# All matmuls of the attention heads as 64-row halves, and the weight casts as eight transfers per head

**Profile.** How to read it: one execution, slowest core, us unless ns; L and a number is a source line. 1 busy time by engine, 2 the same in 40 slices (tenths; PEclk the granted TensorE clock), 3 DMA queues, 4 the chain that set the end, 5 groups by cost and what they waited for, 6 DMA issues and landing times.

```text
span 2431.9 us, 36182 instructions; the slowest of 8 cores (2428.9 to 2431.9 us)
## 1 busy us (share of the span) xinstructions
PE 2336.1 (96%) x12588; PEld 1063.9 (44%) x12834; DVE 1379.5 (57%) x1628; ACT 1027.5 (42%) x1139; POOL 347.0 (14%) x472
## 2 busy tenths in 40 slices
PE   5799998999999999999999999999999999999996
PEld 2344443444444444444444443444444444444443
DVE  7668663787778777877787776110233334443225
ACT  2462113666666666666666675000222221112003
POOL 2100001222112222222122210000111101111110
PEclk9999999999999999999999999999999999999998
DMA  9954521659698787969786021834677777778765
GB/s 149 170 93 85 98 53 20 83 81 116 93 106 107 91 114 85 117 85 120 98 99 90 10 70 64 181 147 164 194 222 235 199 219 217 225 227 278 230 208 194
DMA packets 88223, 330.66 MB, mean 136 GB/s; under 512 B 48112, under 2 KB 52208, under 8 KB 71152
## 3 DMA queue, kind: packets, MB, share of 16 engines
q0 software_dynamic: 42128, 176.28, 46.3%
q1 hardware_dynamic: 45920, 152.06, 19.0%
HBM read 429.07 MB, written 92.27 MB: 214 GB/s over the span
## 4 chain that ended last, share of the span: by engine, by line
PE 92%; DVE 4%; issue 2%; ACT 1%; DMA 1%; DVEq 0%; POOL 0%; ACTq 0%; POOLq 0%
PE MB L1252 35%; PE Qb L819 11%; PE SL L758 9%; PE PC L841 9%; PE UP L322 7%; PE SL L767 6%; PE KVb L798 5%; PE KVb L805 4%; PE KA L264 4%; DVE wtmp L445 1%; DMA wkva_b<-wkva 1%; PE LG L1277 1%; DVE ot L1479 1%; PE SL L850 1%; PE MB L1263 1%
## 5 line engine op out<-in xcount | busy, mean ns | idle before, releaser
L910 ACT ACTIVATE PT<-SL,negB 128x1024 bf16<-128x1024 f32 x512 | 569.6, 1113 | 343.4 <-PE SL L767 197.9
L1009 DVE TENSOR_TENSOR acc<-acc,PT 128x1024 f32<-128x1024 f32 x416 | 527.4, 1268 | 57.6 <-ACT PT L910 30.2
L1252 PE MATMUL MB<-wp,ln2T 128*128 128x512 bf16 x2004 | 449.7, 379 | 2.3
L1252 PE MATMUL MB<-wp,out_all 128*128 128x512 bf16 x2005 | 440.4, 379 | 2.2
L819 PE MATMUL Qb<-q_cT,wqb 128*128 128x512 bf16 x1062 | 302.1, 382 | 9.0 <-issue 4.6
L758 PE MATMUL SL<-q_nT,k_nT 128*128 128x512 bf16 x1021 | 303.9, 379 | 4.4 <-DVE negB L993 1.6
L1252 PEld LDWEIGHTS MB<-wp,out_all 128*128 128x128 bf16 x2048 | 200.1, 98 | 240.7 <-issue 0.3
L1252 PEld LDWEIGHTS MB<-wp,ln2T 128*128 128x128 bf16 x2048 | 200.0, 98 | 239.9
L841 PE MATMUL PC<-PT,v 128*128 128x512 bf16 x991 | 297.8, 379 | 6.1 <-DVE oc L1016 1.7
L1495 DVE BATCH_NORM_STATS2 stt<-ofh 128x6 f32<-128x512 bf16 x128 | 88.9, 694 | 333.7 <-ACT ofh L1379 326.4
L1379 ACT CAST ofh<-MB 128x512 bf16<-128x512 f32 x64 | 37.4, 585 | 336.5 <-PE MB L1252 333.6
(11 more groups left out here) (167 smaller groups left out, 1888.6 us busy)
## 6 DMA issues: line engine op xcount, KB each, us to landing
wp<-wo_s SPq DMA_DIRECT2D x32, 2048.0 KB, 8.9
wp<-wb_s SPq DMA_DIRECT2D x32, 2048.0 KB, 10.7
wo_s<-wo POOLq DMA_DIRECT2D x16, 2048.0 KB, 24.2
wb_s<-wbt POOLq DMA_DIRECT2D x16, 2048.0 KB, 23.8
wqb<-wqb POOLq DMA_DIRECT2D x16, 1152.0 KB, 18.1
xp<-xb POOLq DMA_DIRECT2D x64, 256.0 KB, 10.1
x_own<-xt POOLq DMA_DIRECT2D x24, 512.0 KB, 25.6
wqa<-wqa POOLq DMA_DIRECT2D x12, 1024.0 KB, 9.0
```

Of the source, the lines that this page charges most:

```text
L910: s.activation(out=PT[e % NPT], in_=SL[slot_of(r)][:], func=AF.Exp, bias=negB[h % 2], scale=CSCALE).then_inc(s_exp, 1)
L1009: v.tensor_tensor(out=acc_b if r == KT - 1 else acc_f, in0=acc_f, in1=PT[e % NPT], op=ALU.add).then_inc(s_add, 1)
L1252: inst = t.matmul(MB[tt][:], act, WP[wplace(pc)][:, k2, :], start=(k == 0), stop=(k == 31 and st < 2))
```

**Timings so far.**

- median of 3 executions: 2433.25 us
- profiled execution, time / span: 2433.45 us / 2431.9 us
- PE busy: 2336.1 us (96%)
- DVE busy: 1379.5 us (57%)
- ACT busy: 1027.5 us (42%)
- POOL busy: 347.0 us (14%)
- PE's share of the chain that ended last: 92%
- granted TensorE clock, mean of each core: 0.990 to 0.993

**Task.**

```
x = x + layernorm(attention(layernorm(x)))
x = x + layernorm(ffn(layernorm(x)))          # base product 4096x4096 + routed low-rank experts

# attention(h), for each batch entry of 2048 positions:
q_c = rmsnorm(h @ w_qa)                        # 1536 wide
q   = q_c @ w_qb          -> 32 heads of 128 (nope) + 64 (rope)
kv  = h @ w_kva           -> k_c (512) and one shared k_rope (64)
k_c = rmsnorm(k_c)
kst = k_c @ w_kvb         -> 32 heads of k_nope (128) + v (128)
rope rotates q_rope and k_rope by position
scores = ([q_nope, q_rope] . [k_nope, k_rope]) * 192 ** -0.5
out = softmax(scores) @ v, heads joined, @ w_o
```

**Patch.** In the heads every contraction of 128 rows is done as two of 64 rows, one on rows 0 to 63 and one on rows 64 to 127. The halves are ordered so that neighbours are on different rows and write different PSUM banks; the two halves that write one bank are kept apart by other work and a wait on a semaphore (the new `_a` and `_b` functions). A head is now eight rounds of two tiles. In each round, query halves (512 columns) alternate with key or value halves; for the values, one query half stands beside four 64-row matmuls of 128 columns. The values of two tiles are multiplied one round after their scores. The last round has an order of its own (`t_extra`), since it takes eight query pieces instead of four. While the last two heads run there are no queries to make, and there the keys and values stay 128-row matmuls. ScalarE, VectorE and GpSimd follow the new order of rounds. GpSimd issues each 2 MB cast as eight transfers of 256 KB, each after one more pair of exponentials, and the query weights as three transfers instead of one; the casts thus spread over all 32 heads.

```diff
@@ -724,12 +732,16 @@
 
 
 
-    USES = [f"S{r}" for r in range(0, 6)] + ["SUM"] + \
-        [f"S{r}" for r in range(6, 12)] + ["GUARD"] + \
-        [f"S{r}" for r in range(12, 16)]
-
-    QROUNDS = [6, 1, 1, 4, 2, 1, 2, 1, 1, 5, 4, 1, 3, 2, 2, 0]
-    QSTART = [sum(QROUNDS[:r]) for r in range(KT + 1)]
+    USES = [f"S{r}" for r in range(0, 4)] + ["SUM"] + \
+        [f"S{r}" for r in range(4, 14)] + ["GUARD"] + \
+        [f"S{r}" for r in range(14, 16)]
+
+    NR = KT // 2
+    QPIECE = [0, 4, 8, 12, 16, 20, 24, 32]
+    QEXTRA = 28
+    QOUT = (2, 5, 7)
+    RPARTS = (0, 1, 2, 4)
+    RSUM, RGUARD = 1, 6
     QCOL = [2 * ND, 2 * ND, 0, 0, ND, ND]
...
-    def t_nope(t, h, r, first):
-        for c in range(2):
+    def t_nope(t, h, r, i):
+        for g in range(2):
+            c = i ^ g
             inst = t.matmul(SL[slot_of(r)][:, c * 512:(c + 1) * 512],
-                            k_nT[h % 2][:, r * 128:(r + 1) * 128],
-                            q_nT[h // 2 % 2][h % 2][:, c * 512:(c + 1) * 512],
-                            start=first, stop=not first)
+                            k_nT[h % 2][64 * g:64 * g + 64, r * 128:(r + 1) * 128],
+                            q_nT[h // 2 % 2][h % 2][64 * g:64 * g + 64,
+                                                    c * 512:(c + 1) * 512],
+                            start=(i == 0), stop=(i == 1))
         return inst
 
-    def t_rope(t, h, r, first):
+    def t_rope(t, h, r):
         j = h % 2
         for c in range(2):
             inst = t.matmul(SL[slot_of(r)][:, c * 512:(c + 1) * 512],
                             krope2[64 * c:64 * c + 64, r * 128:(r + 1) * 128],
                             q_rT[h // 2 % 2][64 * c:64 * c + 64, j * 512:(j + 1) * 512],
-                            start=first, stop=not first)
+                            start=False, stop=False)
         return inst
 
-    def t_scores(t, h, r):
+    def t_scores_ready(t, h, r):
         p, j = divmod(h, 2)
         if r == 0:
             t.wait_ge(s_kve, 8 * h + 4)
@@ -778,14 +792,16 @@
             t.wait_ge(s_rope, p + 1)
             if h == 0:
                 t.wait_ge(s_neg, 1)
-        if r % 2 == 1:
-            t_nope(t, h, r, False).then_inc(s_sc, 1)
-            return
         t_slot_free(t, h, f"S{r}")
-        t_nope(t, h, r, True)
-        t_rope(t, h, r, False).then_inc(s_sc, 1)
-        t_slot_free(t, h, f"S{r + 1}")
-        t_rope(t, h, r + 1, True)
+
+    def t_scores_a(t, h, r):
+        t_scores_ready(t, h, r)
+        t_nope(t, h, r, 0)
+        t_rope(t, h, r).then_inc(s_shf, 1)
+
+    def t_scores_b(t, h, r):
+        t.wait_ge(s_shf, 16 * h + r + 1)
+        t_nope(t, h, r, 1).then_inc(s_sc, 1)
 
...
+    def t_guard_keys(t, g, first):
+        return t.matmul(SL[slot("GUARD")][:, 0:S // 8], ones128[64 * g:64 * g + 64, :],
+                        sq_k[64 * g:64 * g + 64, :], start=first, stop=not first)
+
+    def t_guard_queries(t, g, first):
+        return t.matmul(SL[slot("GUARD")][:, 512:512 + Q // 8],
+                        ones128[64 * g:64 * g + 64, :],
+                        sq_q[64 * g:64 * g + 64, :], start=first, stop=not first)
+
+    def t_guard_a(t, h):
+        t.wait_ge(s_sqk, h + 1)
+        t_slot_free(t, h - 1, "GUARD")
+        t_guard_keys(t, 0, True)
+        t_guard_queries(t, 1, True).then_inc(s_ghf, 1)
+
+    def t_guard_b(t, h):
+        t.wait_ge(s_ghf, h)
+        t_guard_queries(t, 0, False)
+        t_guard_keys(t, 1, False).then_inc(s_gmm, 1)
+
+    def t_value_half(t, h, r, g, c, start, stop):
+        return t.matmul(PC[:, c * 512:(c + 1) * 512],
+                        v_sb[h % 2][64 * g:64 * g + 64, r * 128:(r + 1) * 128],
+                        PT[(16 * h + r) % NPT][64 * g:64 * g + 64,
+                                               c * 512:(c + 1) * 512],
+                        start=start, stop=stop)
+
+    def t_values_ready(t, h, r):
+        t.wait_ge(s_exp, 16 * h + r + 2)
         if r == 0:
             t.wait_ge(s_kve, 8 * h + 8)
             if h >= 1:
                 t.wait_ge(s_pc, h)
-        for c in range(2):
-            inst = t.matmul(PC[:, c * 512:(c + 1) * 512],
-                            v_sb[h % 2][:, r * 128:(r + 1) * 128],
-                            PT[(16 * h + r) % NPT][:, c * 512:(c + 1) * 512],
-                            start=(r == 0), stop=(r == KT - 1))
+        else:
+            t.wait_ge(s_pv, 16 * h + r)
+
+    def t_values_a(t, h, r):
+        t_values_ready(t, h, r)
+        for kt in (r, r + 1):
+            for g in range(2):
+                inst = t_value_half(t, h, kt, g, g, kt == 0, False)
+        inst.then_inc(s_vhf, 1)
+
+    def t_values_b(t, h, r):
+        if r % 2 == 0:
+            t.wait_ge(s_vhf, 8 * h + r // 2 + 1)
+        for g in range(2):
+            inst = t_value_half(t, h, r, g, 1 - g, False, r == KT - 1)
         inst.then_inc(s_pv, 1)
 
     def t_sums(t, h):
@@ -850,6 +901,174 @@
             inst = t.matmul(SL[slot("SUM")][:, c * 512:(c + 1) * 512], ones128,
                             acc_b[:, c * 512:(c + 1) * 512], start=True, stop=True)
         inst.then_inc(s_sum, 1)
+
...
+    def t_kv_quarter(t, h, n, g, i):
+
+        p, j = divmod(h, 2)
+        rows = slice(64 * g, 64 * g + 64)
+        if n < 4:
+            inst = t.matmul(KVb[:], wkvb_b[p % 2][rows, i, j * 256:j * 256 + ND],
+                            k_cT[rows, i, n * 512:(n + 1) * 512],
+                            start=(g == 0 and i == 0), stop=(g == 1 and i == 3))
+        else:
+            kt = (n - 4) * 4 + i
+            for k in range(KVK):
+                inst = t.matmul(KVb[:, i * 128:(i + 1) * 128],
+                                k_cT[rows, k, kt * 128:(kt + 1) * 128],
+                                wkvb_b[p % 2][rows, k, j * 256 + ND:j * 256 + 256],
+                                start=(g == 0 and i == 0 and k == 0),
+                                stop=(g == 1 and i == 3 and k == KVK - 1),
+                                skip_group_check=True)
+        return inst
+
+    def t_query_half(t, p, m, g, first):
+        u, k = divmod(m, QRK)
+        c = u % 2
+        rows = slice(64 * g, 64 * g + 64)
+        return t.matmul(Qb[:], wqb_b[p % 2][rows, k, QCOL[u]:QCOL[u] + 128],
+                        q_cT[rows, k, c * 512:(c + 1) * 512],
+                        start=(k == 0 and first), stop=(k == QRK - 1 and not first))
+
+    def t_units_a(t, h, n, p, m, i0, i1):
+        if i0 == 0:
+            t.wait_ge(s_kve, 8 * h + n)
+            if m % QRK == 0:
+                t.wait_ge(s_que, 6 * p + m // QRK)
+        for i in range(i0, i1):
+            t_query_half(t, p, m + i, 1, True)
+            inst = t_kv_quarter(t, h, n, 0, i)
+        if i1 == 4:
+            inst.then_inc(s_uhf, 1)
+
+    def t_units_b(t, h, n, p, m, i0, i1):
+        if i0 == 0:
+            t.wait_ge(s_uhf, 8 * (h - 1) + n + 1)
+        for i in range(i0, i1):
+            inst = t_query_half(t, p, m + i, 0, False)
+            if i == 3 and (m + 4) % QRK == 0:
+                inst.then_inc(s_qu, 1)
+            inst = t_kv_quarter(t, h, n, 1, i)
+        if i1 == 4:
+            inst.then_inc(s_kvu, 1)
+
+    def t_extra(t, h, p, hv, u):
+
+        j = h % 2
+        m = 36 * j + QEXTRA
+        lo, hi = slice(0, 64), slice(64, 128)
+        c0, c1 = slice(0, 512), slice(512, 1024)
+        cr = slice(j * 512, (j + 1) * 512)
+        kn, qn, qr = k_nT[h % 2], q_nT[h // 2 % 2][j], q_rT[h // 2 % 2]
+        rb, ra = KT - 2, KT - 1
+        sb, sa = SL[slot_of(rb)], SL[slot_of(ra)]
+        kb, ka = slice(rb * 128, rb * 128 + 128), slice(ra * 128, ra * 128 + 128)
+        t_scores_ready(t, h, rb)
+        t_values_ready(t, hv, u)
+        t_query_half(t, p, m, 0, True)
+        t.matmul(sb[:, c1], kn[hi, kb], qn[hi, c1], start=True, stop=False)
+        t_query_half(t, p, m + 1, 0, True)
+        t.matmul(sb[:, c1], krope2[hi, kb], qr[hi, cr], start=False, stop=False)
+        t_query_half(t, p, m + 2, 0, True)
+        t_value_half(t, hv, u, 1, 1, False, False)
+        t_query_half(t, p, m + 3, 0, True)
+        t_value_half(t, hv, u + 1, 1, 1, False, False).then_inc(s_xhf, 1)
+        t.matmul(sb[:, c0], kn[lo, kb], qn[lo, c0], start=True, stop=False)
+        t_scores_ready(t, h, ra)
+        t.matmul(sa[:, c1], kn[hi, ka], qn[hi, c1], start=True, stop=False)
+        t.matmul(sb[:, c0], krope2[lo, kb], qr[lo, cr], start=False,
+                 stop=False).then_inc(s_shf, 1)
+        t.matmul(sa[:, c1], krope2[hi, ka], qr[hi, cr], start=False, stop=False)
+        t.wait_ge(s_xhf, h + 1)
+        t.matmul(sb[:, c1], kn[lo, kb], qn[lo, c1], start=False, stop=True)
+        t_query_half(t, p, m, 1, False)
+        t.matmul(sa[:, c0], kn[lo, ka], qn[lo, c0], start=True, stop=False)
+        t_query_half(t, p, m + 1, 1, False)
+        t.matmul(sa[:, c0], krope2[lo, ka], qr[lo, cr], start=False,
+                 stop=False).then_inc(s_shf, 1)
```

(204 more changed lines are left out.)

23 lines of the change are left out of this document (5 added, 18 removed).

**Estimate beforehand.** TensorE was taken to bound the heads, so distances between matmul starts count. From 2433 us, about 50 us of row changes go and about 7 us of waits and value halves return: 2390 us, range 2365 to 2445.

**Outcome.** New time over old: 0.9886, so faster.

The kernel after takes 2405.3 us (median; 2404.6 us at best) where the kernel before takes 2433.0 us: ratio 0.9886, 95% interval 0.9873 to 0.9900, that is 27.7 us or 1.1% less. In some executions the cores of one die had a lower granted clock (0.82 in one of the four here, 2843.3 us); the ratios leave these out. The page of the profiled execution has a span of 2402.5 us (core 0); the slowest core in its trace is core 4 with 2402.7 us.

The account below looks back on a forecast made before the run.

Parts of the forecast that it names:

- faster by over 2%: Whole kernel: outcome class of a time more than 2% below the kernel before, given chance 0.42.
- within 2%: Whole kernel: outcome class of a time within 2% of the kernel before, given chance 0.45.
- A change between 128 and 64 rows costs about 0.1 us: Heads, around the 256 rope groups: each change costs about 0.1 us, 256 x 0.21 or 53 us in all.
- A pair of halves costs what one full matmul did, and the value units lose nothing: Heads: paired halves on different rows take one full matmul's time; value units keep 0.22 us if row groups run freely.
- The rival: Value slots, 32 a head: 0.28 us each instead of 0.22, returning 60 us; slower by over 2% had chance 0.13.
- About 0.2 us a head for waits: Heads: allowance for waits between first and second halves and for the value halves, about 7 us in all.
- The last two heads keep some changes, about 3 us less gain: Last two heads: some row changes remain, leaving about 50 us to gain of the 53 us.
- The casts are not on the path: Heads: the casts were taken to be off the path, with no time added for them.
- a longer loop between scores and exponentials: All heads, in the slow case: stalls of the longer exponential-to-scores loop, 1 us a head, 30 us more.
- the slow case: Whole kernel: slower value slots (60 us) and loop stalls (30 us) give about 2473 us; slower by over 2% had chance 0.13.
- twice the instructions: TensorE in the heads: a cost of halving the matmuls that gives back some gain; no size of its own.

**Why the prediction was right in direction and how its sum came out.**

The forecast was 2390 us, range 2365 to 2445, with "faster by over 2%" and "within 2%" about even; measured were 2405.3 us, 27.7 us below the 2433.0 us of the kernel before. The direction was right, and so was the mechanism in heads 0 to 29. The sum was 15 us too low; the range of 80 us was wide enough to hold a miss in the last two heads.

The main cause of the outcome: TensorE bounds the heads, and it no longer drains between 128-row and 64-row matmuls. Changes of rows in the heads went from 512 to 16, and heads 0 to 29, of which each had 16, fell from 34.48 to 33.11 us: 41 us in all. Putting about 18 changes back into each of these heads, by making most value matmuls 128 rows high again, cost 3.07 us a head and 94 us in all; in that timeline each change takes 0.10 to 0.11 us, 1.8 to 1.9 us a head. The other 1.2 us a head are waits that the same edit brings: second halves that stand too near their first ones (0.9 us) and a longer wait for the query bank (0.3 us). The Trainium skill, "TensorEngine Tiling (Array Packing)", Key Properties, says that changing the tiling mode drains the engine; by that rule the changes cost and the halves do not, and these traces agree, at 0.1 us a change.

Point by point:

- Step: A change between 128 and 64 rows costs about 0.1 us. Verdict: right. In the kernel after, scores follow each other every 0.21 to 0.22 us through nope and rope alike, and the weight loads of the rope part are taken ahead again.
- Step: A pair of halves costs what one full matmul did, and the value units lose nothing. Verdict: right. A query half beside four 128-column key-value halves takes 0.22 us. The rival, that such units would run at 0.28 us for want of load and issue rate, did not happen. The Trainium skill, "TensorEngine Tiling (Array Packing)", Key Properties, says that different tiles can load weights and multiply in parallel. The trace agrees: both row groups start within 0.02 us of each other.
- Step: About 0.2 us a head for waits. Verdict: the term was too small. With 16 changes at 0.103 us gone, a head should fall to 32.83 us; it takes 33.11 us, 0.28 us more, 8.5 us in 30 heads instead of 6. Nearly half of it, 0.13 us, is one wait that comes twice in every other head: the first matmul of a query unit waits until VectorE has read the rope part of the last one from the same bank (in the timeline 0.36 us from the scores at 818.48 to the query half at 818.84, where VectorE's two instructions end at 818.70). That is a wait for a buffer, and not one between halves. Second halves cost when they stand too near their first ones, 0.1 to 0.3 us a place where the values were taken from between them; in heads 0 to 29 of the kernel as it is they are far enough apart. The rest of the 0.28 us was not broken down.
- Step: The last two heads keep some changes, about 3 us less gain. Verdict: this is the step that failed. It counted drains there and not the order of work. In those heads there are no queries to make, TensorE itself waits for exponentials (9.8 us in 17 waits in the kernel after), and what counts is how soon each exponential gets its scores. The new order puts a tile's second halves behind the next tile's first halves, and those wait for an exponential. Heads 30 and 31 went from 28.0 and 23.9 us to 34.8 and 29.1 us, 12.0 us lost. With nothing but the second halves put ahead of that wait in these two heads, the kernel took 2394.6 us, 10.7 us less, and the two heads 31.4 and 23.2 us. The forecast had named a longer loop between scores and exponentials, but for all heads and only as part of the slow case.
- Step: The casts are not on the path. Verdict: true of the kernel before, and of the kernel after only because they are spread. The doubled matmuls nearly double TensorE's 16 KB instruction loads in the heads, 57 to 107. With the halves kept and the casts issued as before, the kernel took 2458.3 us, 53 us more, and all 23 pauses of the slowest core ended 0.85 to 1.81 us behind an instruction load, each with a cast in flight. With the casts alone changed back to one of 2 MB a head it took 2419.7 to 2450.1 us, and with the same eight 256 KB casts of a head issued in a row instead of spread 2459.1 us. GpSimd's side of the change on the old matmuls took 2438.3 us, 5 us slower than before, with 5.2 us of waits of TensorE for the squares that GpSimd now made later. So the halves without the spread casts would have been a loss against the kernel before (2458.3 against 2433.0 us), and no run shows a gain from the spread casts alone; the change is faster only as a whole. That the casts stayed off the path was luck as far as the forecast goes, which did not ask what the doubled instructions do beside them. It listed "twice the instructions" as a cost and looked for it in TensorE's issue rate; by these runs it lies in bringing the instructions in.

Together: 41 us gained in heads 0 to 29, less 12 us lost in the last two, is 29 us. The two profiled executions differ by 29.2 us (spans of 2431.9 and 2402.7 us), the medians by 27.7. Of the 15 us by which the forecast was too low, 12 us are the last two heads and about 3 us the waits in the others.

What stays open: where an instruction load waits while casts are in flight. The trace has only the time in which it runs, about 1 us either way. That the loads ahead of pauses begin late is seen; that they stand behind the casts' bytes is argued from the three runs that put 2 MB in line at once. Of the 3.4 us that head 30 still lost after the order was mended, 2.5 us are second halves right behind their own first halves (0.53 us between starts instead of 0.22, eight times); 0.9 us stay open.

**What to carry to other kernels.**

Where TensorE is the bound and 64-row matmuls stand among 128-row ones, count the changes of rows in the timeline: each costs about 0.1 us, and making everything 64 rows high removes them at no cost in streaming, if, as in this kernel, neighbours are on different rows and in different PSUM banks and a second half has at least two pairs of other work between it and its own first halves (0.53 us from start to start is what the runs show as the least). Look apart at the stretches where TensorE is not the bound, since there the order in which results come free counts and not the rate. And when a change doubles an engine's instructions, look at the instruction queue and at what large transfers run beside it: spread these, and read pauses with "issue" and no semaphore as a sign of it.

**What the runs showed of the hardware that was not expected.**

TensorE can, it seems, run dry of instructions. That is how these runs are best explained: at 16 KB of instructions for every 10 us of work it paused 6 to 26 times per core in 30 heads, for up to 5.5 us, when 2 MB of casts were issued at once, in one transfer or in eight; at one load for every 18 us under the same casts no core had such a pause. With 256 KB at a time, one for each 4 us, it lost 0 to 2 us in all. The pauses differ by core (19.4 to 45.9 us in one run), so the slowest core pays for the unluckiest one. Two groups of 64 rows can also be loaded unevenly without loss: four matmuls of 128 columns on one side of the array and one of 512 on the other took the 0.22 us of the latter.
